# Position-wise convolution: weight transfers split over two issuing engines, four weight buffers, patches asked for in mid row

## The diff under test

SyncE now issues only the first two quarters of a group's weights, and GpSimd (POOL) the other two, on semaphores of their own. The weight tile has four buffers in place of two. The next row's patches are issued by SyncE before the seventh of a row's 14 groups instead of at the end of the row. SyncE's and POOL's programs are written out for all 14 rows with constant addresses. What TensorE, ScalarE and VectorE compute is unchanged; TensorE waits for two semaphores per group.

```diff
--- before.py
+++ after.py
@@ -136,13 +136,14 @@
 
 
     SLOTS = 4
+    DEEP = 4
     AHEAD = 2
     CHUNKS = W // (2 * SLOTS)
     KC = K * C
     with ExitStack() as stack:
         enter = stack.enter_context
         windows = enter(nc.sbuf_tensor("windows", [KC, 2, PER, BATCH * WP], FP32))
-        w_in = enter(nc.sbuf_tensor("w_in", [P, 2, SLOTS, IN_DIM], FP32))
+        w_in = enter(nc.sbuf_tensor("w_in", [P, DEEP, SLOTS, IN_DIM], FP32))
         w_turned = enter(nc.sbuf_tensor("w_turned", [KC, 4, K * P], FP32))
         conv_sb = enter(nc.sbuf_tensor("conv_sb", [P, BATCH, QN], FP32))
         ident = enter(nc.sbuf_tensor("ident_c", [P, P], FP32))
@@ -151,8 +152,8 @@
         ident_ready = enter(nc.semaphore("c_ident"))
         win0 = enter(nc.semaphore("c_win0"))
         win1 = enter(nc.semaphore("c_win1"))
-        w0 = enter(nc.semaphore("c_w0"))
-        w1 = enter(nc.semaphore("c_w1"))
+        w_loaded = [enter(nc.semaphore(f"c_w{k}")) for k in range(DEEP)]
+        w_pooled = [enter(nc.semaphore(f"c_wp{k}")) for k in range(DEEP)]
         turned = enter(nc.semaphore("c_turned"))
         wt_ready = enter(nc.semaphore("c_wt_ready"))
         multiplied = enter(nc.semaphore("c_multiplied"))
@@ -160,12 +161,14 @@
         out_stored = enter(nc.semaphore("c_out"))
         passed = enter(nc.semaphore("c_passed"))
         block = enter(nc.Block())
-        win_loaded, w_loaded = [win0, win1], [w0, w1]
+        win_loaded = [win0, win1]
         xg_rows = xg.rearrange("c h b w -> c h (b w)")
         weight_rows = weight.rearrange("o p i -> o (p i)")
 
 
-        TURN_FREE, WT_FREE, MUL_FREE, COPY_FREE = 2 * SLOTS, SLOTS, 2 * W * PER, 2
+        GROUPS_PER_LAP = 2 * W // SLOTS // DEEP
+
+        TURN_FREE, WT_FREE, MUL_FREE, COPY_FREE = DEEP * SLOTS, SLOTS, 2 * W * PER, 2
 
         def each_half(engine, body):
 
@@ -183,29 +186,43 @@
             with engine.Fori(0, QH // 2) as t:
                 for r in range(2):
                     row = t * 2 + r
-                    body(row, None, None, r, None)
+                    body(t, row, None, None, r, None)
                     for j in range(CHUNKS):
                         for u in range(2):
-                            body(row, row * W + (j * (2 * SLOTS) + u * SLOTS), j, r, u)
+                            body(t, row, row * W + (j * (2 * SLOTS) + u * SLOTS), j, r, u)
+
+        def deep(t, r, j, u):
+
+            n = (r * CHUNKS + j) * 2 + u
+            return n % DEEP, t * GROUPS_PER_LAP + (n // DEEP + 1)
+
+        def load_weights(engine, row, j, u, quarters, loaded):
+
+            first = row * W + j * (2 * SLOTS) + u * SLOTS
+            k, _ = deep(0, row % 2, j, u)
+
+            engine.wait_ge(turned, first + SLOTS)
+            for q in quarters:
+                at = (first + q * QN) * IN_DIM
+                engine.dma_start(w_in[C * q:C * (q + 1), k, :, :].rearrange("o s i -> o (s i)"),
+                                 weight_rows[:, at:at + SLOTS * IN_DIM]).then_inc(loaded[k], 16)
 
         @block.sync
         def _(sp):
-            def body(row, before, j, r, u):
-                if u is None:
-
-                    sp.wait_ge(multiplied, row * (W * PER) + W * PER)
-                    for k in range(K):
-                        sp.dma_start(windows[k:KC:K, r, :, :],
-                                     xg_rows[:, bass.ds(row + k, PER, QH), :]).then_inc(win_loaded[r], 16)
-                    return
-
-                sp.wait_ge(turned, before + SLOTS)
-                for q in range(PER):
-                    at = (row * W + j * (2 * SLOTS) + (u * SLOTS + q * QN)) * IN_DIM
-                    sp.dma_start(w_in[C * q:C * (q + 1), u, :, :].rearrange("o s i -> o (s i)"),
-                                 weight_rows[:, bass.ds(at, SLOTS * IN_DIM)]).then_inc(w_loaded[u], 16)
-
-            each_half(sp, body)
+            def load_windows(row):
+
+                sp.wait_ge(multiplied, row * (W * PER) + W * PER)
+                for k in range(K):
+                    sp.dma_start(windows[k:KC:K, row % 2, :, :],
+                                 xg_rows[:, bass.ds(row + k, PER, QH), :]).then_inc(win_loaded[row % 2], 16)
+
+            load_windows(0)
+            for row in range(QH):
+                for j in range(CHUNKS):
+                    if j == CHUNKS // 2 and row + 1 < QH:
+                        load_windows(row + 1)
+                    for u in range(2):
+                        load_weights(sp, row, j, u, (0, 1), w_loaded)
             for q in range(PER):
 
                 sp.wait_ge(copied, QN // SLOTS + COPY_FREE)
@@ -219,6 +236,10 @@
             pool.wait_ge(ident_ready, 1)
             nc.gpsimd.affine_select(out=ident[:], in_=ident[:], compare_op=ALU.not_equal, fill=1.0, base=0,
                                     pattern=[[-1, P]], channel_multiplier=1).then_inc(ident_ready, 1)
+            for row in range(QH):
+                for j in range(CHUNKS):
+                    for u in range(2):
+                        load_weights(pool, row, j, u, (2, 3), w_pooled)
 
         @block.tensor
         def _(pe):
@@ -233,18 +254,20 @@
                     last = nc.tensor.transpose(w_ps[0:KC, s, k * P:(k + 1) * P], w_in[:, u, s, k::K], ident[:])
                 last.then_inc(turned, 1)
 
-            def body(row, before, j, r, u):
+            def body(t, row, before, j, r, u):
                 if u is None:
                     gate(pe, win_loaded[r], (row - r) * (8 * K) + 16 * K, passed)
                     return
-                pe.wait_ge(w_loaded[u], (row * CHUNKS + j) * (16 * PER) + 16 * PER)
+                k_in, lap = deep(t, r, j, u)
+                pe.wait_ge(w_loaded[k_in], lap * (8 * PER))
+                pe.wait_ge(w_pooled[k_in], lap * (8 * PER))
                 for s in range(AHEAD):
-                    turn(before, s, u)
+                    turn(before, s, k_in)
 
                 pe.wait_ge(copied, (row * CHUNKS + j) * 2 + (u + 1))
                 for s in range(SLOTS):
                     if s + AHEAD < SLOTS:
-                        turn(before, s + AHEAD, u)
+                        turn(before, s + AHEAD, k_in)
 
                     pe.wait_ge(wt_ready, before + (s + 1 + WT_FREE))
                     for k in range(K):
```

## The program it belongs to

```python
# x (32, 32, 56, 56); weight (32, 3136, 288); all float32
patches = _unfold(gn(x), 3, 1, 1)               # (B, 288, 3136)
patches = patches.transpose(0, 2, 1)            # (B, 3136, 288)
out = jnp.einsum('bpi,opi->bop', patches, weight) + bias[None]
x = x + out.reshape(B, 32, 56, 56)
x = x + graph_attention(gn(x))                  # 16 nearest neighbours of each position
```

## Baseline

| | before |
|---|---|
| median of 3 runs | 12411.11 us |
| the profiled execution's own time | 12415.89 us |
| its span in the trace | 12414.2 us |
| mean granted TensorE clock | 0.948 |
| TensorE / VectorE / ScalarE busy | 83% / 83% / 82% |
| first and last product of the convolution, from the span's start | 206.3 us, 1137.4 us |

### Its profile

How to read it: one execution, slowest core, us unless ns; L and a number is a source line. 1 busy time by engine, 2 the same in 40 slices (tenths; PEclk the granted TensorE clock), 3 DMA queues, 4 the chain that set the end, 5 groups by cost and what they waited for, 6 DMA issues and landing times. The chain is left out here.

```text
span 12414.2 us, 345180 instructions
## 1 busy us (share of the span) xinstructions
PE 10245.6 (83%) x125146; PEld 7668.4 (62%) x125146; DVE 10343.8 (83%) x23897; ACT 10206.3 (82%) x11576; POOL 3005.3 (24%) x1648
## 2 busy tenths in 40 slices
PE   2774678888888888888888888888888888878875
PEld 2564356666666666666666666666666666656654
DVE  1000599999999999999999999999999999999997
ACT  2332489999898999989999998898998989979986
POOL 0000022222222222222222222222222222222221
PEclk9897889999999999999999999999999999999998
DMA  9666800000000000000000000000000000000003
GB/s 153 169 167 175 254 9 16 17 16 16 16 16 16 16 16 16 5 16 16 16 17 16 17 16 16 16 17 16 17 16 4 16 16 17 16 15 16 16 4 127
DMA packets 267617, 481.85 MB, mean 39 GB/s; under 512 B 196964, under 2 KB 197348, under 8 KB 248356
## 3 DMA queue, kind: packets, MB, share of 16 engines
q1 hardware_dynamic: 261348, 407.82, 13.9%
q0 software_dynamic: 4608, 51.38, 1.2%
HBM read 353.59 MB, written 105.50 MB: 37 GB/s over the span
## 5 line engine op out<-in xcount | busy, mean ns | idle before, releaser
L871 PE MATMUL psum<-ident_a,masked 128*128 128x128 f32 (+1 forms) x40000 | 5529.8, 286 | 575.0 <-ACT turned_sb L991 485.1
L871 PEld LDWEIGHTS psum<-ident_a,masked 128*128 128x128 f32 (+1 forms) x40000 | 4790.7, 193 | 1807.9 <-issue 1733.2
L820 POOL TENSOR_TENSOR masked<-masked,shares_a 128x784 f32<-128x784 f32 x1600 | 2984.7, 1865 | 7765.8 <-DVE doubts L1068 5058.4
L1062 DVE MAX8 found<-scores 128x8 f32<-128x224 f32 x11200 | 3440.0, 378 | 138.6 <-ACT scores L964 63.8
L991 ACT ACTIVATE turned_sb<-psum 128x512 f32<-128x512 f32 (+1 forms) x5600 | 2948.5, 565 | 251.4 <-PE psum L871 177.3
L964 ACT ACTIVATE scores<-psum 128x1568 f32<-128x1568 f32 x1600 | 2372.8, 1483 | 825.4 <-DVE minus_top L1101 712.8
L1101 DVE CUSTOM_DVE_ANT_0 masked<-masked,scores 128x3136 f32<-128x3136 f32 x800 | 2724.3, 3405 | 0.2 <-DVE scores L1093 0.2
L976 ACT ACTIVATE masked<-masked,minus_top 128x3136 f32<-128x3136 f32 x800 | 2353.9, 2942 | 0.0
L956 ACT ACTIVATE masked<-shares_a,own 128x3136 f32<-128x3136 f32 x800 | 2328.2, 2910 | 1.0
L848 PE MATMUL psum<-points 32*128 32x392 f32 x12800 | 1596.0, 564 | 29.8 <-DMA rows<-table 16.9
L890 PE MATMUL psum<-turned_sb,rows 128*32 128x128 f32 (+1 forms) x40000 | 1524.8, 281 | 0.5 <-ACT inverse_sb L972 0.5
(11 more groups left out here) (134 smaller groups left out, 5368.6 us busy)
## 6 DMA issues: line engine op xcount, KB each, us to landing
w_in<-in_L_conv_weight_dram SPq DMA_DIRECT2D x784, 144.0 KB, 2.8
points<-unit SPq DMA_DIRECT2D x128, 392.0 KB
shares_a<-share SPq DMA_DIRECT2D x32, 1568.0 KB
windows<-xg SPq DMA_DIRECT2D x42, 928.0 KB, 11.5
xg<-padded SPq DMA_DIRECT2D x32, 406.0 KB, 17.1
table<-table_sb SPq DMA_DIRECT2D x32, 404.2 KB
rows<-table SPq DMA_DIRECT2D x32, 396.0 KB
x_in<-in_x_dram POOLq DMA_DIRECT2D x8, 1568.0 KB, 12.6
```

The costliest lines, as they stand in the source:

```text
L820: nc.gpsimd.tensor_tensor(m, m, shares[:, t.half, k * width:(k + 1) * width], ALU.add).then_inc(logits_ready, 1)
L871: last = nc.tensor.matmul(ps[0:width, bank + u * P:bank + (u + 1) * P], masked[:, t.ring, j * P:j * P + width], ident[:], start=True, stop ...
L1062: n = step(nc.vector.max(found[:, t.par, c, :], scores[:, t.par, c * PART:(c + 1) * PART]))
```

## Measured

The edit hardly moved the run time (-0.46%).

| | before | after |
|---|---|---|
| median of 6 runs each, alternating | 12409.48 us | 12354.47 us (12333.71 to 12367.03) |
| ratio, 95% interval | | 0.9954 (0.9942 to 0.9967) |
| profiled execution: span | 12414.2 us | 12365.4 us |
| convolution, first transpose to last product | 204.2 to 1137.6, 933.4 us | 205.2 to 1096.1, 890.9 us |
| everything behind it | 11276.6 us | 11269.3 us |

The kernel became 55 us faster (0.46%) where 176 us were forecast. The convolution gave 42.5 us of it in the profiled executions: 72 us of gaps less, but 30 us more of active time for the same products.

The account below looks back on a forecast made before the run. TensorE's products were to bound the convolution: 14 x 48.3 = 676 us, plus 14 us slow clock and instruction fetch, plus 65 us stalls, makes 755 us. Against 931 us that saves 176 us: 12235 us, range 12185 to 12300.

Parts of the forecast that it names:

- the direction: Whole kernel: faster, with 176 us saved; chances 0.95 for faster, 0.03 for no change, 0.02 for slower.
- the later stages stay: Behind the convolution: the change acts in the convolution alone and leaves the later stages untouched.
- the waits of 13 us at each row's end: Convolution, row ends: TensorE stands still 13.0 us for late-asked patches; with slow transposes about 185 us, moved under the products.
- the small waits for weights within a row: Convolution, within rows: groups wait 0.4 to 1.2 us for weights, about 45 us in all; four buffers remove them almost wholly.
- 14 us for slow-clock moments and instruction fetch: Convolution: allowance of 14 us in all, added to the product time for slow-clock moments and instruction fetch.
- 13 x 5 = 65 us of stalls: Convolution, 13 rows: SyncE's weights queue behind patches, 13 + 4 us of transfers against 11 us lead, about 5 us each.
- 14 x 48.3 = 676 us: Convolution: TensorE's time for 14 rows, each 14 groups of 3.45 us, before stalls and allowances are added.

## Afterwards

### Why the prediction was wrong

**The main cause of the outcome.** The change removed all 215.8 us of TensorE's waits for transfers in the convolution, and TensorE then waited for its own instructions: 129.0 us of gaps that each end 1.2 to 1.9 us after a 16 KB instruction packet has landed, 98.8 us of them at the patch bursts that now run while TensorE computes. Such a burst is the three queued transfers, 2.85 MB, that load a row's patches. With the patch transfers of rows 2 to 13 left out, the convolution fell from 890.9 to 760.1 us; with the same bytes in 12 small transfers over the row, to 805.1 us, and the kernel's ratio to the kernel before from 0.9954 to 0.9890. A burst in a queue thus holds back more than the data behind it.

**Right: the direction, and that the later stages stay.** The forecast was 12235 us, in a range from 12185 to 12300 us; it is 12354 us, 0.46% below the kernel before. What follows the convolution differs by 7 us between the two profiled executions.

**Right: both kinds of wait leave.** The forecast said that the waits of 13 us at each row's end and the small waits for weights within a row go. None is left. Before, the row-end waits were 9.4 to 14.3 us, 167.6 us in all where the forecast put about 185 us with the slow transposes behind them (its own 14 us for 13 rows make 182), and the small ones 48.2 us. What keeps them away is the depth of the weight buffers: with two buffers instead of four 109.0 us came back and the kernel was 0.14% slower than before the change. With all transfers on SyncE again the ratio to the kernel before was 0.9945, and with the patches asked for behind the row's last weights 0.9939; the intervals of both overlap that of the changed kernel, 0.9942 to 0.9967. Neither the second issuing engine nor the mid-row ask was needed, each left out by itself; both left out at once was not run.

**Wrong: the step that failed is the term "14 us for slow-clock moments and instruction fetch and 13 x 5 = 65 us of stalls" on top of 14 x 48.3 = 676 us,** which is the time of 14 rows at the full clock without a gap. The additions were 215 us (890.9 - 676) and not 79 us:

- instruction gaps 129.0 us, 98.8 us of them at the bursts. The forecast saw a stall at each burst, but of another kind and two thirds of the size: it reckoned with weights late behind the patches, 65 us. Whether the weights would have made TensorE wait, had its instructions come, these runs don't tell: up to 18.7 us passed from issue to landing, and the gaps gave them the time.
- the six loop jumps 26.5 us, 4.1 to 4.7 us each. The sum had no term for them. They were there before, under the 13 us waits at every second row's end.
- slow clock, 735.4 - 676 = 59 us. Before, it had cost 30 us (705.6 - 676). After the gap of 4.53 us the granted clock was 0.50, the 1.2 GHz level, from 338.0 to 342.6 us, and nine transposes took 2.16 instead of 1.23 us. Before the change the clock was at that level for 191 us of the stage, after it for 195 us. But before, 134 of those microseconds passed in gaps, which it could not lengthen, and 57 us in active time (in one wait of 12.9 us at a row's end it was already 0.65 on average); after, 42 us passed in gaps and 153 us in active time. Where the bursts were spread, the lower level held for 82 us, 74 of them in active time, and the active time was 718.1 us.

The row of before that could have warned, from the view of waits in the convolution (total us, times, longest):

```profile
PE w_ps L233 <- DMA w_in<-in_L_conv_weight_dram: 421.6, 103, 204.2
...
PE conv_ps L253 <- issue: 12.0, 9, 3.0
```

Nine gaps in the middle of products, 12.0 us, are put down to "issue", beside 215.8 us of gaps over 0.25 us for transfers (the 204.2 us are the stage before). And the demand can be counted: 180 instruction packets over 676 us of products is one every 3.8 us, against 4.4 us as the median spacing before and after. That is a hint and no proof, since the spacing holds TensorE's own slow stretches too; with the patches left out it was 4.1 us. A wait hides whatever is slow at the same time, and this one hid instruction supply.

The Trainium skill, page "Runtime: NRT & Kernel Launch", section "Instruction fetch mechanics", says that instructions come in 16 KiB blocks of 256 over a DMA queue that the sequencer drives, that the cost of a block boundary is mostly hidden, and that a taken branch outside of the window stalls. By that figure TensorE's 42336 matrix instructions in this stage make an estimated 165 of the 180 packets. The trace agrees on the blocks (packets of 16384 bytes) and on the branch (4.1 to 4.7 us where the loop jumps back), and it disagrees on the hiding: 129.0 us of gaps in this stage.

Why a packet starts late, and not that it does, stays open. The runs show that the burst delays its start and that its own time stays as it was (median 1.21 us before, 1.14 us after). On which engine's ring it stood was not to be seen. The Trainium skill, page "DMA: Bandwidth & Descriptors", section "Queues, rings and completion order", says that each DMA engine takes turns between its queues in whole packets of many descriptors. That would fit a delay that grows with large queued transfers, but no run here isolates it.

### What to carry to other kernels

Before removing a data wait, ask what else arrives during it. An engine with many short instructions (here about 216 matrix instructions in 3.45 us) lives on a stream of instruction packets that shares the DMA engines with the data; when "issue" gaps stand in the middle of a run of products, where no semaphore is waited for, look at the instruction queue. Cut large prefetches into small transfers spread over the computation rather than queue them at once: that alone took the gain from 0.5% to 1.1%. And when a change has three parts, undo each: here the gain was lost only when the buffer depth was undone.

### What the hardware showed that was not expected

- An instruction supply gap ends 1.2 to 1.9 us after the end of the 16 KB packet that it waited for.
- During a burst that held the DMA engines at a share of 1.00, the space between the starts of instruction packets rose from 4.4 us (median) to between 7.1 and 10.1 us, twice a burst.
- Small transfers issued by POOL (144 KB, 32 partitions) took 0.49 us to issue and 3.3 us to land, SyncE's 0.42 us and 3.4 us (medians).
- Where its loop jumped back, TensorE stood still for 4.1 to 4.7 us, as soon as nothing else hid it.
